# Another timetable for the first two batches and for the value products of an attention kernel

## The edit

There is a table of its own for the projections of batches 0 and 1, and for their transfers to and from DRAM. The value products, and the fold, normalisation and addition behind them, come one step later, and with them the later batches' V0, V1, QK3 and the second transfer out. The transposed rows of a batch are loaded 14 steps earlier; the rows of batches 1 to 7 are loaded after them. The clearing of `vh` moves to step -18, the ones in `ks` are written as pairs of bfloat16 in one float, and TensorE waits for the ones and for the mask where it first uses them. In a step, the turn of the maxima is issued after the fold and the value products.

```diff
 PROJECT = {"MD": -13, ..., "XT1": -1,
-           "QK0": 1, "QK1": 2, "QK2": 8, "V0": 9, "V1": 10, "QK3": 11}
-FIRST_OUT, FIRST_IN, SECOND_OUT, NEXT_ROWS = 3, 8, 12, -26 + 16
+           "QK0": 1, "QK1": 2, "QK2": 8, "V0": 10, "V1": 11, "QK3": 12}
+FIRST_PROJECT = (
+    {"MD": -29, "MU": -28, "DN": -27, "UP0": -26, "UP1": -25, "LN": -20, "XH": -20, "XT0": -19, "XT1": -17,
+     "QK0": -15, "QK1": -14, "QK2": -8, "QK3": -5, "V0": 1, "V1": 2},
+    {"MD": -4, "MU": -3, "DN": -2, "UP0": -1, "UP1": 0, "LN": 2, "XH": 2, "XT0": 3, "XT1": 4,
+     "QK0": 5, "QK1": 6, "QK2": 8, "V0": 9, "V1": 10, "QK3": 11})
+FIRST_OUT, FIRST_IN, SECOND_OUT, NEXT_ROWS = 3, 8, 13, -24
+FIRST_STACKS = ((-13, -12, -4, -3), (7, 8, 12, 16))
+TWO_ONES = float(np.array([0x3F803F80], np.uint32).view(np.float32)[0])
+    CLEAR_AT = -18
...
-            at_step[H * (n - 1) + lead].append((n, name))
+            at_step[FIRST_PROJECT[n][name] if n < 2 else H * (n - 1) + lead].append((n, name))
+    for s in STEPS:
+        at_step[s].sort(key=lambda entry: entry[0])
+    stack_steps = {n: FIRST_STACKS[n] if n < 2 else tuple(H * (n - 1) + lead for lead in (
+        FIRST_OUT, FIRST_IN, SECOND_OUT, H)) for n in range(B)}
...
-        g, left = divmod(s - LAG - GH, GH)
+        g, left = divmod(s - LAG - GH - 1, GH)
...
-            sp.dma_start(x1[:, NQ:], x_rows[:, NQ:]).then_inc(x_rest_in, 16)
...
+                for n in range(1, B):
+                    if s != (1 if n == 2 else H * (n - 1) + NEXT_ROWS):
+                        continue
                     sp.wait_ge(proj_full, proj(n - 1, "DN") + 1)
                     sp.dma_start(xt, x_t[n].rearrange("(k p) s -> p k s", p=P)).then_inc(xt_in, 16)
+                    if n == 1:
+                        sp.dma_start(x1[:, NQ:], x_rows[:, NQ:]).then_inc(x_rest_in, 16)
...
             pe.wait_ge(ident_ready, 1)
-            pe.wait_ge(mask_ready, 2)
-            pe.wait_ge(ones_ready, 1)
             def scores(g, u):
+                if g == 0 and u == 0:
+                    pe.wait_ge(mask_ready, 2)
             def scores_by_key(g, u):
+                if g == 0 and u == 0:
+                    pe.wait_ge(ones_ready, 1)
...
-                if shift_of(s) is not None:
-                    shift_turn(shift_of(s))
                 if weighed(s - 1) is not None:
                     fold_group(weighed(s - 1))
                 if weighed(s) is not None:
                     weigh_group(weighed(s))
+                if shift_of(s) is not None:
+                    shift_turn(shift_of(s))
...
-            for par in range(2):
-                v.memset(vh[par][:], 0.0).then_inc(v_cleared, 1)
-            dve.wait_ge(v_cleared, 2)
-            for par in range(2):
-                v.memset(vh[par][:, :, :, HD:HD + 1], 1.0).then_inc(v_cleared, 1)
-            v.memset(ks[KROWS:KROWS + SHIFT], 1.0).then_inc(ones_ready, 1)
+            def clear():          # the same four memsets, called where s == CLEAR_AT
...
+            v.memset(ks[KROWS:KROWS + SHIFT].bitcast(F32), TWO_ONES).then_inc(ones_ready, 1)
```

More of the change, by code:

```diff
@@ L267, in _ @@
         def _(sp):
+            x_rows = x.rearrange("b (t p) d -> p (b t) d", p=P)
             sp.dma_start(condt[:], cond_t).then_inc(cond_in, 16)
@@ L274, in _ @@
             sp.dma_start(xt, x_t[0].rearrange("(k p) s -> p k s", p=P)).then_inc(xt_in, 16)
-            x_rows = x.rearrange("b (t p) d -> p (b t) d", p=P)
             sp.dma_start(x1[:, 0:NQ], x_rows[:, 0:NQ]).then_inc(x_in, 16)
             sp.dma_start(wqkv[:], wqkv_t.rearrange("(k p) n -> p k n", p=P)).then_inc(wqkv_in, 16)
-            sp.dma_start(x1[:, NQ:], x_rows[:, NQ:]).then_inc(x_rest_in, 16)
             def half_out(n, half):
@@ L304, in _ @@
             for s in STEPS:
[L305 to L318, removed]
+                for n, (first_out, first_in, second_out, second_in) in stack_steps.items():
+                    if s == first_out:
+                        half_out(n, 0)
+                    if s == first_in:
+                        half_in(n, 0)
+                    if s == second_out:
+                        half_out(n, 1)
+                    if s == second_in:
+                        half_in(n, 1)
+                for n in range(1, B):
+                    if s != (1 if n == 2 else H * (n - 1) + NEXT_ROWS):
+                        continue
                     sp.wait_ge(proj_full, proj(n - 1, "DN") + 1)
                     sp.dma_start(xt, x_t[n].rearrange("(k p) s -> p k s", p=P)).then_inc(xt_in, 16)
+                    if n == 1:
+                        sp.dma_start(x1[:, NQ:], x_rows[:, NQ:]).then_inc(x_rest_in, 16)
                 i, h = divmod(s, H)
@@ L627, in _ @@
             v = nc.vector
-            for par in range(2):
-                v.memset(vh[par][:], 0.0).then_inc(v_cleared, 1)
-            dve.wait_ge(v_cleared, 2)
-            for par in range(2):
-                v.memset(vh[par][:, :, :, HD:HD + 1], 1.0).then_inc(v_cleared, 1)
-            v.memset(ks[KROWS:KROWS + SHIFT], 1.0).then_inc(ones_ready, 1)
+            def clear():
+                for par in range(2):
+                    v.memset(vh[par][:], 0.0).then_inc(v_cleared, 1)
+                dve.wait_ge(v_cleared, 2)
+                for par in range(2):
+                    v.memset(vh[par][:, :, :, HD:HD + 1], 1.0).then_inc(v_cleared, 1)
+            v.memset(ks[KROWS:KROWS + SHIFT].bitcast(F32), TWO_ONES).then_inc(ones_ready, 1)
             dve.wait_ge(x_in, 16)
@@ L700, in _ @@
             for s in STEPS:
+                if s == CLEAR_AT:
+                    clear()
                 normal = [n for n, name in at_step[s] if name == "LN"]
```

## What the kernel has to compute

```python
x = x + attn(cond(x, cond_512))   # the part that the change touches
x = x + ffn(cond2(x, cond_512))   # mixture of experts, untouched

def cond(hidden, conditions):     # per batch: weights scaled and shifted by the condition
    w_down = down_project * dg + db            # dg, db, ug, ub = conditions @ (four matrices)
    w_up = up_project * ug + ub
    return relu(hidden @ w_down) @ w_up + hidden

def attn(x):                      # 16 heads of 16 numbers
    xn = layernorm(x) * gamma + beta
    q, k, v = split(xn @ w_qkv.T)              # q scaled by 16 ** -0.5
    sim = where(causal_mask, -max, q @ k.T)
    return softmax(sim) @ v
```

## The kernel as it stood

| | |
|---|---|
| median of 3 runs | 989.51 us |
| profiled execution, its own time | 994.68 us |
| its span | 992.9 us |
| mean granted TensorE clock | 0.879 |
| TensorE busy | 749.6 us (75%) |
| VectorE, ScalarE, GpSimd busy | 554.1, 426.3, 401.6 us |

### One profiled run, no edit

How to read it: one execution, slowest core, us unless ns; L and a number is a source line. 1 busy time by engine, 2 the same in 40 slices (tenths; PEclk the granted TensorE clock), 3 DMA queues, 4 the chain that set the end, 5 groups by cost and what they waited for, 6 DMA issues and landing times. The chain is left out here.

```text
span 992.9 us, 15049 instructions
## 1 busy us (share of the span) xinstructions
PE 749.6 (75%) x4892; PEld 483.7 (49%) x4892; DVE 554.1 (56%) x1262; ACT 426.3 (43%) x934; POOL 401.6 (40%) x607
## 2 busy tenths in 40 slices
PE   2556679988899888998785877879685199999920
PEld 0223345544555445454453524434575188888820
DVE  5212566667576666676664713634674056666645
ACT  0101145544455444554453542724663066666610
POOL 1211245335453453534431332644777434444420
PEclk9755899999999999999997978959798589999975
DMA  7053716445364552644527006122000113333269
GB/s 241 0 116 76 137 33 132 67 86 114 66 133 66 97 111 56 135 65 97 102 65 204 2 1 182 72 67 79 20 24 25 50 54 97 91 97 92 86 206 334
DMA packets 82356, 93.78 MB, mean 94 GB/s; under 512 B 39087, under 2 KB 71000, under 8 KB 79082
## 3 DMA queue, kind: packets, MB, share of 16 engines
q1 hardware_dynamic: 69482, 76.69, 33.3%
q0 software_dynamic: 5504, 11.54, 3.3%
q10 hardware_dynamic: 7296, 4.59, 1.5%
HBM read 61.73 MB, written 30.67 MB: 93 GB/s over the span
## 5 line engine op out<-in xcount | busy, mean ns | idle before, releaser
L640 DVE TENSOR_REDUCE nmax<-s_b 128x1 f32<-128x512 f32 (+3 forms) x512 | 213.3, 481 | 105.8 <-PE s_b L445 105.8
L568 ACT ACTIVATE probs_t<-t_b 128x512 f32<-128x512 f32 (+1 forms) x384 | 180.1, 526 | 184.2 <-PE t_b L457 183.0
L1362 PE MATMUL ebank<-ew_hi,split 128*128 (+1 forms) x624 | 151.8, 307 | 12.4 <-DVE x L1536 6.4
L441 PE MATMUL s_b<-ks,qs 96*128 96x512 bf16 (+3 forms) x512 | 141.7, 305 | 6.0 <-DVE nmax L640 4.6
L457 PE MATMUL t_b<-qs,ks 99*128 99x512 bf16 (+3 forms) x512 | 132.4, 304 | 9.9 <-DMA qs<-shift_p 9.1
L404 POOL TENSOR_SCALAR_AFFINE_SELECT probs_t<-probs_t 128x384 f32<-128x384 f32 x128 | 67.0, 523 | 178.2 <-ACT probs_t L568 178.2
L1362 PEld LDWEIGHTS ebank<-ew_hi,split 128*128 128x128 f32 (+1 forms) x624 | 108.8, 193 | 29.8 <-issue 19.7
L481 PE MATMUL ot_b<-probs_t,vh 128*32 128x512 f32 (+3 forms) x1024 | 93.4, 504 | 30.3 <-POOL probs_t L407 20.1
L1339 POOL DMA_INDIRECT yr_d<-arena x72 | 69.0, 959 | 98.8 <-DVE arena L1566 96.7
L445 PE MATMUL s_b<-causal,ident_b 128*128 128x128 bf16 x512 | 100.2, 222 | 0.0
L390 POOL TENSOR_TENSOR arena<-arena,zeros 128x512 bf16<-128x512 f32 x32 | 33.2, 1038 | 164.6 <-DVE arena L684 164.6
(11 more groups left out here) (190 smaller groups left out, 1272.0 us busy)
## 6 DMA issues: line engine op xcount, KB each, us to landing
stack_d<-arena SPq DMA_DIRECT2D x16, 768.0 KB, 4.2
qs<-stack_d SPq DMA_DIRECT2D x96, 128.0 KB, 4.6
arena<-yr_d SPq DMA_DIRECT2D x16, 512.0 KB, 10.5
arena<-in_w_dram SPq DMA_DIRECT2D x9, 704.0 KB, 4.5
ks<-stack_d SPq DMA_DIRECT2D x16, 384.0 KB, 7.8
arena<-disp_d SPq DMA_DIRECT2D x36, 128.0 KB, 2.6
arena<-in_x_t_dram SPq DMA_DIRECT2D x8, 512.0 KB, 5.6
ks<-stack_d SPq DMA_DIRECT2D x16, 256.0 KB, 8.5
```

What stands on the lines that cost most here:

```text
L441: nc.tensor.matmul(s_b[u][:, at:at + (qt + 1) * P], qs[0:KROWS, ring(g), g % HALF, qt * P:(qt + 1) * P], ks[0:KROWS, ring(g), g % HALF, 0: ...
L568: nc.scalar.activation(probs_t[:, group % 2, g % GH, u * S:u * S + m], t_b[u][:, 0:m], ACT.Exp).then_inc(exp_done, 1)
L640: v.tensor_reduce(nmax[:, g // GH % 2, g % GH * NQ + qt:g % GH * NQ + qt + 1], s_b[u][:, at:at + (qt + 1) * P], AX_X, ALU.max, negate=True ...
L1362: last = nc.tensor.matmul(y_b(n), h(c, m), w[0:m, bass.ds(e, 1), c, :].rearrange("p a n -> p (a n)"), start=c == 0 and i == 0, stop=c == F ...
```

## Expected

TensorE was taken to set the pace, busy nearly all the time in the loop over heads. From 989.5 us, 24 for the start and 13 net for the loop came off, giving 952 us, 8 in 10 between 932 and 974.

## Measured

Faster: a run takes 3.2% less time than it did.

The changed kernel takes 958.86 us (median of 4 runs, 957.71 to 960.52); the kernel before, beside it, 989.26 us. The ratio is 0.9679, 95% interval 0.963 to 0.9728. The profiled execution took 958.6 us, its span is 956.8 us.

A forecast was written before the change was run, and what follows sets the result against it.

The forecast's parts named there:

- the start: Ahead of the first score: idle and early work leave, first product by key at 99 instead of 122.61, 24 us earlier.
- the loop over heads: Loop over heads: value products lose waits of 30.3 us, less a shared head's cost and VectorE's share; net 13 us.
- The load of the rows: At the start: TensorE's wait of 6.25 us for the transposed rows goes.
- The idle time ahead of the value products: Loop: value products wait 30.3 us, 20.1 for GpSimd's clearing, which is over one head later.
- the eviction ahead of the turn of the maxima: Loop: fourth query and key projection now shares the turn's head, costing 1.4 us a batch, about 10 in all.
- VectorE taking the rest back: Loop: VectorE, nearly as full per head as TensorE, takes back some of the remaining gain; no separate size given.
- the order of turn and value product does nothing: Loop: issuing the turn after the value products has no effect in itself, as they no longer share a head.
- the way to slower: Crowded first eight heads and colliding transfers give back 24 us, shared head outweighs the lag: about 1001 us; slower 0.03.

## Review

### Why the prediction held, and which term of it failed

The prediction was 952 us (932 to 974), as 24 us from the start and 13 us net from the loop over heads; measured were 958.9. **The main cause of the gain is the start, and it is all of it**: with the value products put back to their old step and the new start kept, the kernel took 958.59 us against 990.57 before, the same as with both changes. The start gave some 8 us more than predicted and the loop 13 us less, so it is partly luck that the sum came as near as 7 us.

**The start, 24 us predicted, about 32 measured.** The reading was right: TensorE stood idle to 18.72 us behind a 10.30 us memset, and work that the first score did not need stood ahead of it. The memset took 5.18 us in the new form (estimated 5.2), the first product came at 4.39 us (estimated 7), the first score at 54.12 (58), the first eight heads grew from 29.2 to 38.65 us (41), the first product by key came at 92.77 us (99). Each estimate but the memset's erred a little to the same side. Some of that belongs to the execution that was profiled and not to the change: TensorE's granted clock was 0.74 ahead of the first product by key in the kernel before, and 0.78 in the same instructions of the kernel with the value products moved alone, which reached it 4.5 us sooner. Taken apart, the freed first product alone brought 14.0 us, and the new timetable with its earlier loads alone 17.2 us.

The memset's halving agrees with the Trainium skill, "VectorE: DVE Perf Modes", section "Zero memsets can be issued as uint32 (trn2)", by which a memset costs one cycle per element whatever its type; here it was ones and not zeros, and 12288 elements of bfloat16 took 10.30 us, 6144 of float32 took 5.18, which is 0.84 ns each.

**The load of the rows** was counted as one wait of 6.25 us at the start. There were two: TensorE waited another 5.15 us for rows at 114.02 us in the kernel before, and both waits went with the earlier load. With the value products moved and the rows still late the kernel took 1009.1 us: the down projection came ahead of the value products and waited 2.5 us a batch for its rows. With the load 14 steps earlier that kernel took 977.26 us, which is 13.2 under the kernel before, although its first two batches follow the old timetable. So of the 17.2 us of timetable and loads, the loads may be the larger part; the two were not run apart.

**The loop, 13 us net predicted, none measured. This is the step that failed.** The idle time ahead of the value products went as forecast, from 30.3 to 2.0 us. The cost set against it was only the eviction ahead of the turn of the maxima, 1.4 us a batch. That wait came (eight cases of 1.4 us in four batches, four before), but the larger one was missed: 4.1 us a batch ahead of the transposes of the next batch. The value products had stood between the turn and those transposes; behind them and their wait ran the chain GpSimd's inverse root, VectorE's normalisation, VectorE's emptying of the maxima's bank, which ended at 268.24 us in one batch of the kernel before, 2.2 us ahead of the transposes. With the value products moved a head away the chain lies open, 16.3 us in four batches, as much as the 16.3 us removed.

With the fourth query and key projection (QK3) moved from step 12 to step 9 the kernel took 938.67 us, 20.2 less than the changed kernel: the step that it shared with the turn and the normalisation costs what the move of the value products had won. In that kernel the pause at the transposes was still 3.0 us, so the normalisation makes the larger share of it, and QK3 makes 1.1 us of it and the 1.4 at the turn; the two are 2.5 us a batch, and the middle fell by about 2.5 as well. The kernel's total fell by more than these waits, partly in code that the edit does not touch (4.4 us after attention); the cause of that stays open. QK3 was not moved with the value products at their old step, so it is not shown that the 20.2 us need both moves.

**Where the lag (the value products one step later) does pay** is the last two batches, which have no or few projections left: from the first fold of batch 5 to that of batch 7 it is 97.7 us instead of 111.3. 4.8 us of it is the wait at the value products; 6.8 us is another wait, seen in no term of the prediction. ScalarE issues the transfer of the maxima behind its copy of the value products of that step. Before, one such transfer was issued just behind the load of the 3.9 MB for the next stage, and the product by key waited:

```profile
521.77 0.42 SPq L335 DMA_DIRECT2D arena<-in_w_dec_dram  x1
...
523.86 0.51 ACTq L609 DMA_DIRECT2D qs<-shift_p  x1
...
538.29 0.61 PE L457 MATMUL t_b<-qs,ks 99*128 99x512 bf16 x1 [8.93 <-DMA qs<-shift_p]
```

After, the value products no longer stand ahead of that transfer, and it goes first:

```profile
499.20 1.79 ACTq L626 DMA_DIRECT2D qs<-shift_p  x3
...
500.53 0.56 SPq L350 DMA_DIRECT2D arena<-in_w_dec_dram  x1
...
508.11 0.39 PE L474 MATMUL t_b<-qs,ks 99*128 99x512 bf16 x1 [2.10 <-DMA qs<-shift_p]
```

The traces of all eight kernels go with the order of the two. Where the maxima's transfer was issued 2.1 us behind the load (the four kernels with the value products at their old step), TensorE waited 8.9 to 9.3 us; where it was issued 0.1 us ahead, 6.7 us; where it was 0.8 to 1.4 us ahead, 1.9 to 2.5 us. That the order is the cause is read from these traces; no run changed it by itself.

**VectorE taking the rest back** did not happen: the scores' idle time went from 6.0 to 3.7 us, and VectorE's share of it shrank. That the order of turn and value product does nothing was right for the changed kernel: in no step do they stand together there, and both orders give TensorE the same instructions in the same order. Of the way to slower (crowded first heads, colliding transfers, a shared head that costs more than the lag returns) a part came: the first eight heads took 9.5 us more, but the first score came 39.3 us earlier, and the shared head cost about as much as the lag returned.

### What to carry to other kernels

Before counting the wait that a move takes away as gain, ask what else ran to its end behind it: list what the same engine does next and what that waits for, as the next wait may be as long. A step that fills itself with a projection, a turn and a normalisation costs their chain across all engines, not one eviction; here moving one projection to an emptier step was worth 20.2 us, and the move of the value products itself nothing. Work in front of the first useful instruction, such as a memset or a wait for a constant needed only later, is a likely gain: here 14.2 us of it gave 14.0 us in the total. And look for every wait on a load that could be issued earlier, not only the first: here there were two, of 6.25 and 5.15 us.

### What the runs showed of the hardware

A small transfer beside a large one waits for a good part of it. The 4 KB rows of maxima take 3.0 us to land in the median between 440 and 540 us of the kernel before; three of them, the first issued 2.1 us behind the 3.9 MB load and on the other queue, took 9.7 to 13.2 us, while the load itself took 18.2. The Trainium skill, "DMA: Bandwidth & Descriptors", section "Queues, rings and completion order", says that each DMA engine goes round between the queues packet by packet. By that a small transfer shares with a large one and need not wait for its end. The trace agrees in that the rows landed before the load did, though by under 2 us.

TensorE's busy time for the same products differs from kernel to kernel, with the clock. In four middle batches with the same 1600 products it was 215.55 us at a granted clock of 0.97 in the kernel before, with 30 us of idle time, and 222.91 us at 0.92 with the lag alone, with 46.5 us of idle time: 7.4 us on top of the 16.4 of idle time. But the sum of idle time does not settle the clock: with the value products put back and the new start kept, it was 27.1 us of idle time, and still 218.98 us of busy time at 0.94. Why the clock differs between these kernels stays open.
